# Second row's keys and values computed inside the first row's attention, keys staged through DRAM

### What does this kernel compute?

```python
# x: (2, 256, 256), key = value = ctx: (2, 4096, 192), 16 heads of 16
def _l2norm(x, eps=1e-12):
    n = jnp.sqrt(jnp.sum(x * x, axis=-1, keepdims=True))
    return x / jnp.maximum(n, eps)
Qp = query @ Wq + bq
K = _l2norm(key @ Wk + bk)          # norm over all 256 columns
V = value @ Wv + bv
Q = _l2norm(Qp)
Q = Q.reshape(B, Nq, NUM_HEADS, HEAD_DIM).transpose(0, 2, 1, 3)
K = K.reshape(B, Nk, NUM_HEADS, HEAD_DIM).transpose(0, 2, 1, 3)
V = V.reshape(B, Nk, NUM_HEADS, HEAD_DIM).transpose(0, 2, 1, 3)
scores = jnp.einsum('bhqd,bhkd->bhqk', Q, K) * SCALE
attn = jax.nn.softmax(scores, axis=-1)
out = jnp.einsum('bhqk,bhkd->bhqd', attn, V)
out = out.transpose(0, 2, 1, 3).reshape(B, Nq, EMBED_DIM) @ Wo + bo
x = out + Qp                        # then a layer norm
```

### What was edited?

The second row's key and value projection is cut into 272 single matmuls ("pieces"), which are dealt out over steps 6 to 122 of the first row's attention, behind the weighting of each step. They use PSUM banks 6 and 7, so the scores of this stage have two pairs of banks instead of three. The key evictions of the second row go to VectorE, the squares stay on ScalarE between exponentials. Both rows have value tiles and inverse norms of their own. The large key tile is gone: keys of either row are staged by part, 128 partitions at a time, in two slots, stored to a DRAM tensor after each chunk, and `load_key_pairs` fetches six copies from there instead of twelve from SBUF. In the first attention the context of the second row is asked for ahead of the second key half; the order was the other way round.

```diff
+def store_keys(sp, s, b, c, stored):
+
+    sp.dma_start(s.k_parts[b, :, :, :, c * CHUNK:(c + 1) * CHUNK].rearrange("a d p n -> p a d n"),
+                 s.k_staged[:, c % K_SLOTS, :, :, :].bitcast(F32)).then_inc(stored[c % K_SLOTS], 16)
+
...
             @block.sync
             def _(sp):
-                for c in range(SLOTS, CHUNKS):
-                    sp.wait_ge(v_done, 2 * (c - SLOTS + 1))
-                    load_context_parts(sp, core, b, s.c, c)
-                    if c == CHUNKS // 2 + 2:
-                        if b == 0:
-                            sp.wait_ge(pairs_padded, 2)
-                        sp.wait_ge(k_hi, CHUNKS * 2)
-                        sp.wait_ge(k_lo, CHUNKS * 2 + 4)
-                        load_key_pairs(sp, s, keys, 0, 0, k_ready)
+                for c in range(CHUNKS):
+                    sp.wait_ge(k_lo, 2 * c + 4)
+                    store_keys(sp, s, 0, c, stored)
+                    if c + SLOTS < CHUNKS:
+                        sp.wait_ge(v_done, 2 * (c + 1))
+                        load_context_parts(sp, core, 0, s.c, c + SLOTS)
+                    if c == CHUNKS // 2:
+                        sp.wait_ge(pairs_padded, 2)
+                        for slot in range(K_SLOTS):
+                            sp.wait_ge(stored[slot], CHUNKS // 2 // K_SLOTS * 16)
+                        load_key_pairs(sp, s, 0, 0, 0, k_ready)
...
                 def keys_hi(c, d):
+                    if c >= K_SLOTS:
+                        act.wait_ge(stored[c % K_SLOTS], c // K_SLOTS * 16)
                     act.wait_ge(k_done, c * 2 + d + 1)
-                    for half in range(2):
-                        rows = slice(GD * half, GD * (half + 1))
-                        act.activation(keys[rows, 2 * d + half, bass.ds(c * CHUNK, CHUNK)], psum[rows, 2 + d, :],
-                                       ACT.Identity, bias=s.bk[rows, d:d + 1]).then_inc(k_hi, 1)
+                    act.activation(staged[:, c % K_SLOTS, 0, d, :], psum[:, 2 + d, :], ACT.Identity,
+                                   bias=s.bk[:, d:d + 1]).then_inc(k_hi, 1)
...
                 def keys_lo(c, d):
-                    for half in range(2):
-                        rows, other = slice(GD * half, GD * (half + 1)), slice(GD * (1 - half), GD * (2 - half))
-                        dve.wait_ge(k_hi, c * 4 + 2 * d + half + 1)
-                        cols = bass.ds(c * CHUNK, CHUNK)
-
-                        dve.scalar_tensor_tensor(keys[other, 2 * d + half, cols], psum[rows, 2 + d, :],
-                                                 s.bk[rows, d:d + 1], keys[rows, 2 * d + half, cols].bitcast(F32),
-                                                 ALU.add, ALU.subtract).then_inc(k_lo, 1)
...
+                    dve.wait_ge(k_hi, c * 2 + d + 1)
+                    dve.scalar_tensor_tensor(staged[:, c % K_SLOTS, 1, d, :], psum[:, 2 + d, :], s.bk[:, d:d + 1],
+                                             staged[:, c % K_SLOTS, 0, d, :].bitcast(F32), ALU.add,
+                                             ALU.subtract).then_inc(k_lo, 1)
...
 HT = KT // 2
-PAIR_COPIES = 3 * GROUP
-
-
-def load_key_pairs(sp, s, keys, g, half, k_ready):
+PAIR_COPIES = 2 * 3
+HALVES = 2 * GROUPS
+STEPS1 = GROUPS * KT
+
+
+def load_key_pairs(sp, s, b, g, half, k_ready):
     cols = slice(half * HT * P, (half + 1) * HT * P)
+    for r in range(2):
+        for i, part in enumerate((0, 1, 0)):
+            to = GD * r + HD1 * i
+            rows = s.k_parts[b, part, g // 2, GD * (g % 2):GD * (g % 2 + 1), cols]
+            sp.dma_start(s.k_pairs[to:to + HD1, half, :, :].bitcast(F32),
+                         rows.rearrange("(t r w) n -> r w t n", r=2, w=HD1)[r, :, :, :]).then_inc(k_ready[half], 16)
+
...
+KV_FROM, KV_TO = 6, 123
+KEY_PASSES = 5
+KV_TILES = ("key0", "value0", "norm", "key1", "value1")
+PIECES_OF_TILE = {"key0": 5, "key1": 5, "norm": 4, "value0": 10, "value1": 10}
+PIECE_COST = {"key0": 18, "key1": 18, "norm": 18, "value0": 10, "value1": 10}
+
+
+def next_row_pieces():
+
+    pieces = []
+    for c in range(CHUNKS + 1):
+        for kind in KV_TILES:
+            if (kind == "norm" and c >= 1) or (kind != "norm" and c < CHUNKS):
+                pieces += [(kind, c - (kind == "norm"), n) for n in range(PIECES_OF_TILE[kind])]
+    whole = sum(PIECE_COST[kind] for kind, c, n in pieces)
+    of_step = {step: [] for step in range(STEPS1)}
+    spent = 0
+    for piece in pieces:
+        of_step[KV_FROM + spent * (KV_TO - KV_FROM) // whole].append(piece)
+        spent += PIECE_COST[piece[0]]
+    return of_step
+
+
+def kv_bank(kind, c):
+
+    return 6 + (5 * (c + (kind == "norm")) + KV_TILES.index(kind)) % 2
+
+
+def l1x_attention_and_next_keys(core, s, inv_norm, k_ready, stored):
...
+    last_step = {(kind, c): step for step in pieces for kind, c, n in pieces[step]}
+    with ExitStack() as ctx:
+        PROB_SLOTS = 3
+        probs = core.sbuf(ctx, "probs1", [P, PROB_SLOTS, GROUP, L])
+        sq = core.sbuf(ctx, "k1_squared", [P, 2, 2, CHUNK])
...
+        with nc.Block() as block:
+            @block.sync
+            def _(sp):
+                for c in range(SLOTS):
+                    load_context_parts(sp, core, 1, s.c, c)
+                for slot in range(K_SLOTS):
+                    sp.wait_ge(stored[0][slot], CHUNKS // K_SLOTS * 16)
+                load_key_pairs(sp, s, 0, 0, 1, k_ready[0])
+                for n in range(HALVES):
+                    sp.wait_ge(k_lo, 2 * n + 2)
+                    store_keys(sp, s, 1, n, stored[1])
+                    if n + SLOTS < CHUNKS:
+                        sp.wait_ge(v_done, 2 * n + 2)
+                        load_context_parts(sp, core, 1, s.c, n + SLOTS)
+                    sp.wait_ge(pv_done, (n + 1) * HT)
+                    if n + 2 < HALVES:
+                        load_key_pairs(sp, s, 0, (n + 2) // 2, n % 2, k_ready[0])
+                    else:
+                        for slot in range(K_SLOTS):
+                            sp.wait_ge(stored[1][slot], CHUNKS // 2 // K_SLOTS * (n % 2 + 1) * 16)
+                        load_key_pairs(sp, s, 1, 0, n % 2, k_ready[1])
+
+            @block.gpsimd
+            def _(pool):
+                for c in range(CHUNKS):
+                    pool.wait_ge(squared, c * 2 + 2)
+                    pool.tensor_tensor(sq[:, c % 2, 0, :], sq[:, c % 2, 0, :], sq[:, c % 2, 1, :],
+                                       ALU.add).then_inc(sq_summed, 1)
+
+            @block.vector
+            def _(dve):
+                def keep_keys(c, d):
+                    kept_hi, kept_lo = (staged[:, c % K_SLOTS, part, d, :] for part in range(2))
+                    bank = kv_bank(f"key{d}", c)
+                    if c >= K_SLOTS:
+                        dve.wait_ge(stored[1][c % K_SLOTS], c // K_SLOTS * 16)
+                    dve.wait_ge(k_done, c * 2 + d + 1)
+                    dve.tensor_scalar(kept_hi, psum[:, bank, :], s.bk[:, d:d + 1], None, ALU.add).then_inc(k_hi, 1)
+                    dve.wait_ge(k_hi, c * 2 + d + 1)
+                    dve.scalar_tensor_tensor(kept_lo, psum[:, bank, :], s.bk[:, d:d + 1], kept_hi.bitcast(F32), ALU.add,
+                                             ALU.subtract).then_inc(k_lo, 1)
...
+                def keep_output(g):
+                    dve.wait_ge(pv_done, (g + 1) * KT)
+                    dve.tensor_copy(s.o_raw[:, g, 0:L], psum[:, g % 2, 0:L]).then_inc(kept, 1)
...
+            @block.scalar
+            def _(act):
+                def weights(step):
+                    act.wait_ge(s_done, step + 1)
+                    if step >= PROB_SLOTS:
+                        act.wait_ge(pv_done, step - PROB_SLOTS + 1)
+                    bank = 2 + 2 * (step % 2)
+                    act.activation(probs[:, step % PROB_SLOTS, :, :], psum[:, bank:bank + 2, :].rearrange("p t (a q) -> p (t a) q", q=L),
+                                   ACT.Exp, scale=inv_norm[0][:, step % KT:step % KT + 1]).then_inc(p_ready, 1)
+
+                def squares(c, d):
+                    if c >= 2:
+                        act.wait_ge(n_done, c - 1)
+                    act.wait_ge(k_lo, c * 2 + d + 1)
+                    act.activation(sq[:, c % 2, d, :], psum[:, kv_bank(f"key{d}", c), :], ACT.Square,
+                                   bias=s.bk[:, d:d + 1]).then_inc(squared, 1)
+
+                for step in range(STEPS1):
+                    weights(step)
+                    for c in range(CHUNKS):
+                        for d in range(2):
+                            if step == last_step[f"key{d}", c] + 2:
+                                squares(c, d)
+                act.wait_ge(n_read, CHUNKS)
+                act.activation(norm[:, :], inv_norm[1][:, :], ACT.Sqrt).then_inc(n_step, 1)
+
+            @block.tensor
+            def _(pe):
+                passes = ((0, cA_hi), (1, cA_hi), (0, cA_lo), (2, cB), (3, cB))
+
+                def scores(step):
```

(159 more changed lines are left out.)

74 lines of the change are left out of this document (58 added, 16 removed).

### What does the profiler show before the change?

The page is one execution under the profiler, slowest core; times in us unless marked ns, Lnnn a source line. Parts: engine busy times, 40 slices in busy tenths (PEclk is TensorE's granted clock), DMA queues, the critical chain, the costliest instruction groups (busy, mean ns, idle before and its releaser), DMA issues. The chain is left out here.

```text
span 1874.1 us, 33175 instructions
## 1 busy us (share of the span) xinstructions
PE 1673.8 (89%) x13404; PEld 1137.5 (61%) x13404; DVE 894.3 (48%) x1377; ACT 1168.7 (62%) x1478; POOL 721.5 (38%) x368
## 2 busy tenths in 40 slices
PE   5889999999899999999998675969999899866795
PEld 2566777777577776777765454458445744443684
DVE  3465565565655656565542534247001600264584
ACT  1247777777767778777772422027998799624483
POOL 2007676675556757676683031012000100110344
PEclk9899999999999999999999797989999899977798
DMA  5470000000302100000030200025662545500594
GB/s 179 129 242 7 7 13 7 18 7 7 108 1 117 42 7 18 7 18 1 2 90 1 68 1 3 17 68 129 142 102 52 127 80 100 129 5 2 179 313 154
DMA packets 95125, 126.41 MB, mean 67 GB/s; under 512 B 22968, under 2 KB 74016, under 8 KB 90880
## 3 DMA queue, kind: packets, MB, share of 16 engines
q1 hardware_dynamic: 91712, 120.66, 23.9%
q10 hardware_dynamic: 2496, 1.54, 0.3%
q0 software_dynamic: 768, 2.10, 0.3%
HBM read 76.79 MB, written 26.48 MB: 55 GB/s over the span
## 5 line engine op out<-in xcount | busy, mean ns | idle before, releaser
L814 POOL TENSOR_TENSOR sums<-sums,probs 128x1024 f32<-128x1024 f32 x223 | 530.8, 2380 | 245.0 <-ACT probs L850 228.4
L927 DVE TENSOR_REDUCE part_max<-psum_banks 128x2 f32<-128x1024 f32 (+1 forms) x256 | 312.5, 1224 | 122.9 <-PE psum_banks L1111 119.3
L868 ACT ACTIVATE psum_banks<-shift 128x1024 f32<-128x1024 f32 x256 | 258.1, 1032 | 16.8 <-DVE shift L948 11.3
L850 ACT ACTIVATE probs<-psum_banks 128x1024 f32<-128x1024 f32 x240 | 233.5, 1022 | 47.1 <-PE psum_banks L1143 46.9
L2803 ACT ACTIVATE probs<-psum_banks,k_inv_norm 128x1024 f32<-128x1024 f32 x256 | 258.1, 1259 | 2.8 <-PE psum_banks L2818 2.8
L1158 PE MATMUL psum_banks<-probs,values 128*64 128x256 f32 x2048 | 251.4, 387 | 0.0
L1143 PE MATMUL psum_banks<-q_hi,keys 64*128 64x256 f32 x2048 | 199.9, 293 | 0.7 <-ACT psum_banks L868 0.7
L919 DVE TENSOR_TENSOR keys<-psum_banks,keys 128x512 fp32r<-128x512 f32 x128 | 88.5, 692 | 217.0 <-ACT keys L827 217.0
L1158 PEld LDWEIGHTS psum_banks<-probs,values 128*64 128x64 f32 x2048 | 136.2, 137 | 84.8 <-issue 27.5
L1143 PEld LDWEIGHTS psum_banks<-q_hi,keys 64*128 64x128 f32 x2048 | 149.4, 186 | 46.4 <-issue 42.3
L2830 PE MATMUL psum_banks<-probs,values 128*32 128x256 f32 x2048 | 166.6, 398 | 3.0 <-ACT probs L2803 3.0
(11 more groups left out here) (483 smaller groups left out, 2695.8 us busy)
## 6 DMA issues: line engine op xcount, KB each, us to landing
k_pairs<-keys SPq DMA_DIRECT2D x192, 128.0 KB, 4.3
c_parts<-ctx_parts SPq DMA_DIRECT2D x48, 256.0 KB, 4.3
w_gate_up<-in_L_ffn_gate_proj_w SPq DMA_DIRECT2D x15, 512.0 KB, 4.8
w_gate_up<-in_L_ffn_up_proj_w SPq DMA_DIRECT2D x15, 512.0 KB, 5.9
w_down<-in_L_ffn_down_proj_w SPq DMA_DIRECT2D x15, 512.0 KB, 7.5
wk_pair<-wkv_parts SPq DMA_DIRECT2D x16, 256.0 KB, 3.0
wv_quad<-wkv_parts SPq DMA_DIRECT2D x8, 512.0 KB, 3.9
ctx_parts<-cA_hi SPq DMA_DIRECT2D x2, 2048.0 KB, 11.2
```

The costliest lines, as they stand in the source:

```text
L814: pool.tensor_tensor(sums[:, :, :, :], probs[:, 0, :, :, :] if step == 1 else sums[:, :, :, :], probs[:, step % SLOTS, :, :, :], ALU.add). ...
L850: act.activation(probs[:, step % SLOTS, :, :, :], scores, ACT.Exp, scale=SCALE0).then_inc(p_ready, 1)
L868: act.activation(psum[:, bank:bank + 2, :].rearrange("p h (k q) -> p h k q", q=L), shift[:, m % 2, :, None, :].to_broadcast([P, 2, 2, L]), ...
L927: dve.tensor_reduce(part_max[:, :, i, c], psum[:, bank:bank + 2, 0:width], AX, ALU.max).then_inc(m_read, 1)
```

### How long did it take before?

| what | value |
| --- | --- |
| time, median of 3 runs | 1872.42 us (1872.21 to 1872.96) |
| time of the profiled execution | 1876.23 us |
| its span | 1874.1 us, 33175 instructions |
| PE (matmul) busy | 1673.8 us (89%) |
| PEld (weight load) busy | 1137.5 us (61%) |
| ACT (ScalarE) busy | 1168.7 us (62%) |
| DVE (VectorE) busy | 894.3 us (48%) |
| POOL (GpSimd) busy | 721.5 us (38%) |
| mean granted TensorE clock | 0.945 |
| DMA | 126.41 MB, mean 67 GB/s |

### Did it help?

The edit cost 3.2% of the run time.

The changed kernel takes 1932.93 us (median of 4 runs, 1930.80 to 1937.65) against 1872.69 us before; the ratio is 1.0322, 95% interval 1.0305 to 1.0339. It is 60 us slower, where 27 us of gain were forecast. The profiled execution has a span of 1932.5 us against 1874.1 us, so 58.4 us are to be found in the trace.

What follows compares the result with a forecast made beforehand. It took ScalarE to bound the first attention. Taking 53 us off the path, against 19 us longer attention, 5 us at the block's end and 2 us of late copies, gave 1846 us, 1831 to 1864 us 8 times in 10.

Steps and rivals of the forecast that it cites:

- 27 us of gain: Whole kernel: 53 us off the path, less 19 us longer attention, 5 us and 2 us; 1846 us forecast.
- ScalarE sets the 1.0 us step: First attention: ScalarE is busy throughout, its exponentials making a step 1.01 us.
- TensorE has a hole of 0.4 us: First attention: the score load waits 0.41 us a step for ScalarE, leaving TensorE about 0.6 us of own work.
- a step of 1.17 us: Changed attention steps: TensorE 0.98 us, ScalarE 1.10 us, plus mutual waits; 117 x 0.16 = 19 us longer.
- the strongest way to the other side: First attention: hole unusable, 1.49 us a step, attention 56 us longer, kernel 1882 us; slower by over 0.2% had 0.05.
- The fewer score banks: First attention: TensorE and ScalarE wait for each other with two pairs instead of three, within the 1.17 us step.
- 2 us for them: Copies arriving late behind context loads and stores: 2 us added.
- the first row's key stage even: First row's key stage: no net change, with half as many, fuller evictions but stores beside its loads.
- I had counted 5 us: End of the block: 5 us for the norms' tail, the function table and the start of the next block.

### Why was the prediction wrong?

**What bounds the first attention.** I had said that ScalarE sets the 1.0 us step and that TensorE has a hole of 0.4 us, because its weight load idles 0.41 us in each step and the trace puts that down to ScalarE. This step failed, and everything hung on it. With the exponential cut from 1.01 us to 0.69 us of ScalarE's time in each step, the kernel took 1873.23 us, 0.9992 of before (0.9981 to 1.0004), still 50 steps in 50 us, with the same 0.41 us idle. TensorE needs 0.43 us for the scores and 0.57 us for the weighting and is full; ScalarE's 1.01 us only happened to be as long. The load idles while the weighting matmuls stream; the profile put the idle time down to ScalarE before and to nobody in that run. The profile's own row, TensorE busy 50.00 of 50.00 us, was right here, and I had argued it away. The Trainium skill's page "TensorE: Matmul & The Clock Gate", section "The mechanism", says that a weight load overlaps matmuls under way only if it goes to another row group; this case's trace agrees in these 0.41 us, where the weighting covers all 128 rows, but not elsewhere. In the separate key and value stage before, the loads were busy 2.44 us within the 2.63 us of twenty matmuls on the same 128 rows:

```profile
1471.93 2.44 PEld L2664 LDWEIGHTS psum_banks<-wkv,c_parts 128*128 128x128 f32 x20
```

So what keeps the next load from starting under the weighting stays open; that it isn't ScalarE is shown.

**What the change puts on the path.** I had forecast a step of 1.17 us. Measured is 1.55 us in most steps without a wait: 0.43 us of scores, 0.57 us of weighting and 0.54 us for the burst of moved matmuls. **The main cause of the loss is that the moved matmuls pay in full on an engine without room, and dearer than where they stood.** Three such matmuls a step added to 117 steps of the kernel before, with nothing else beside two pairs of score banks instead of three, made it 65 us slower (1941.06 against 1876.07 us, the latter with the banks alone), more than the 53 us of the stage that the change takes off the path. In the separate stage a chunk's twenty value matmuls took 2.6 us, 0.13 us each; in a burst between small-tile matmuls three take 0.54 us instead of 0.39 us. I had named this as the strongest way to the other side, 1.49 us a step and 1882 us; its step was right within 0.06 us, and 5 in 100 for any slower outcome was far too little. Its time was 50 us short, as it left out the waits and late transfers below. The Trainium skill's page "TensorEngine Tiling (Array Packing)", section "Key Properties", says that a change of tiling mode drains TensorE; the 0.15 us by which a burst exceeds its dense time agree, though no run parts a drain from a first load that nothing hides.

Adding the matmuls to the old kernel shows their price; taking them away from the new one doesn't give it back. With one projection pass instead of five (and the later output copy told of below) the kernel took 1930.97 us, 8 us more than with five. TensorE's stops for ScalarE's probabilities grew from 6.8 to 20.7 us, and the mean granted clock of the mixed stage (the first row's attention with the second row's keys and values in it) fell from 0.99 to 0.78. So the moved matmuls are enough for a loss, but they aren't the only limit of this schedule: with a fifth of the passes it was still 57 us over before.

**Waits between the engines.** The fewer score banks that I had feared cost 0 to 5 us (1.0015, 1.0000 to 1.0029). What I had missed is the order within engines. VectorE copied a group's output, for which it waited 5.4 us, ahead of a key eviction; ScalarE's square of those keys, which stands ahead of the next exponentials, waited for that eviction; TensorE stopped 3.2 us, and its clock was 0.50 for the next 17 us. With the copy one chunk later the kernel took 1923.28 us, 9.7 us less.

**Late copies.** I had allowed 2 us for them and called the first row's key stage even. With a third of the key copies the kernel took 1909.83 us, 23 us less: 6 us of it before the first attention, 15 us in the second row's attention, whose work the change doesn't touch, and 1 us between. In the first row's key stage the copies held up a store of staged keys, and ScalarE waited 10.2 us for the slot, 2.9 us with a third of the copies. From DRAM the median time to landing was 9.7 us, against 4.3 us from SBUF before, and in the second row's attention each half must be there in 16 steps of 1 us; TensorE stood 10.0 us there waiting for copies. That rows fetched from DRAM would land like rows fetched from SBUF was an unsaid assumption. Whether the source alone, the six transfers of 256 KB in place of twelve of 128 KB, or their order makes them slow wasn't tried.

**The sum.** Off the path go 53 us. On it come about 65 us of TensorE, 10 us for the order on VectorE and 23 us for the transfers; that is 45 of the measured 60 us. (4 of the 23 us lie behind the last exponential, where there are no key copies, so the transfers may be worth only 19 to 20 us.) The other 15 us lie mostly in the mixed stage: its waits for the other squares (TensorE idles 6.8 us for probabilities even with the copy later), steps with two key passes, which take 1.66 us instead of 1.55 us, and the end of the block, 6 us from the end of the last exponential to the next stage's first, for which I had counted 5 us. How they share the rest stays open. With the output copied later and a third of the key copies, if the two gains add up, the kernel would still be at 1900 us, 27 us over before: the transfers alone don't make the loss.

### What carries over to other kernels?

An idle stretch of TensorE's weight load isn't room: before filling it, add the starts of the matmul groups in one step; if they follow one another without a gap the engine is full, whatever releaser the load names. Cutting the other engine's work, or adding as many idle matmuls as one wants to hide, tells it in one run, before the large change is built. Matmuls moved between tiles of another shape are to be priced by the burst, and an instruction that waits long ahead of the chain's own (a copy, a square) can cost its wait and then a stretch at half clock, here 3.2 us and 17 us.

### What did the runs show of the hardware that I hadn't expected?

A stop of about 3 us of TensorE was followed by 17 us at a granted clock of 0.50, the lower of its two levels (1.2 GHz), in the changed kernel, and stops of up to 2.8 us by several such stretches in the kernel with one pass. The step at half clock was 1.73 us, not 2.00 us, for the one of 1.00 us at full clock: the scores took 0.73 us and the weighting 1.00 us (at 1311.36 us of the kernel before).

With one pass instead of five the mixed stage took 216.9 us against 207.4 us: less work on the fullest engine made the kernel slower, as its stops grew from 6.8 to 20.7 us and its mean granted clock fell from 0.99 to 0.78.
